# A four-layer graph network kernel: sorted edge 128 j + p of a group kept in table row 4 p + j

## The chip, the cores and the metric

One Trainium2 chip, one NeuronCore. The metric is the device time of one execution of the whole program in microseconds (us).

## What is computed

`reference` takes 50,000 nodes with 128 features and 25,000 edges (src random, dst sorted by value after a draw that favours low node numbers) and adds four message-passing layers to x, each on h = relu(layernorm(x)):

```
x = x + L0(h)   # two SAGE convolutions: mean of h[src] over dst, @ Wl, + h @ Wr + b
x = x + L1(h)   # messages h[src] * MLP(edge_attr_50), segment_sum over dst, MLP, plus h
x = x + L2(h)   # relu([h[dst], h[src], edge_attr_128, u] @ W1.T) summed over dst, then W2
x = x + L3(h)   # attention: softmax over the edges of one src, values summed over src, @ Wout + b
```

A segment sum over dst (L0 to L2) or over src (L3) is what orders the work: edges are put in sorted order, and a running sum along the sorted edges, reset where the key changes, gives at the last edge of each node the sum for that node.

## The kernel before

The program is a chain of stages with a barrier after each (`end_phase`, L201): set-up, a count of the edges of each destination (L353), a counting sort by destination (`sort_edges`, L518), a stage that reads the sorted keys back into columns (`sorted_columns`, L654), the two convolutions (L747, L1012), `first_layer` (L1290), `second_layer` (L1679), `scores` with the second counting sort, by source (L1967), `softmax_by_source` (L2255) and `third_layer` (L2405). The edges are padded to 25,088, that is NG = 49 groups of ROWS = 512. Each of the six large stages is one software pipeline over the 49 groups: `ring_loop` (L42) emits for each engine a list of (lag, function), and engines wait for each other by semaphores with counted values; the order of the list is the order on the engine.

**How a group lies.** A tile is [128 partitions, J = 4, 128 features]. The kernel before puts the edge with sorted position 4 p + j of its group at partition p, column j. Such a tile is one contiguous piece of a DRAM table (`block_rows`, L185, "(p j) d"). The running sums are taken along 512 edges in transposed form [128 features, 512 edges], in sorted order. So a transposed tile j has to land in the columns j, 4 + j, 8 + j, ... of its PSUM bank: `in_order` (L194) makes that view, with a step of 4 fp32 elements (16 bytes), `tile_columns` (L198) takes it or the contiguous one by a flag, and `turn_tiles` (L220) issues the four transposes. Where summed columns are later used as the stationary operand of a product that gives rows again, `in_order` picks every fourth column of a [128, 512] tile in SBUF.

**Products with such a stationary operand**, 4 or 8 matmuls in a group, each of which the profile shows as two passes (a weight load on PEld and a matmul on PE, since operands are fp32): L992 (first convolution, 8 passes, each pair followed by two passes of L994 whose operand is contiguous), L1275 with L1277 in the same manner (second convolution), L1615 (`first_layer`, 8 passes), L1953 and L1954 (`second_layer`, 16), L2232 and L2233 (`scores`, 16, with 256 moving columns), L2521 (`third_layer`, 8). L1008 (`products`) is the same kind of product with a contiguous operand.

**Row numbers.** `x_table` carries for each node the table row of its last edge (written at L560 from `node_cols`, computed by DVE at the head of `sort_edges`, L587 to L601, ahead of the sort's pipeline). Later stages gather by it (`gather`, L228: four indirect DMAs issued by POOL).

**The last two stages.** `softmax_by_source` computes for each edge sorted by source the row of `out` that it writes (row_f, L2333 to L2336), and stores it as add_rows (L2305). `third_layer` loads values, factors, masks and these rows (L2436 to L2452) on SP, DVE scales and scans, PE multiplies (L2521), DVE adds (L2504) and POOL scatters 4 x 128 rows to `out` (L2461), with two buffers of o.

## Time and profile before

| what | value |
|---|---|
| median of 3 runs | 4507.86 us (4493.95 to 4528.06) |
| the profiled execution's own time | 4478.81 us |
| its span, first to last instruction | 4477.1 us |
| PE, matmul | 2895.6 us busy (65%), 13162 instructions |
| PEld, weight load | 2173.3 us busy (49%) |
| DVE | 2953.1 us busy (66%) |
| ACT | 1690.9 us busy (38%) |
| POOL | 2522.1 us busy (56%) |
| mean granted TensorE clock | 0.79 |

The profile is one execution. No engine is busy for more than two thirds of the span, but the span is a chain of stages with different limits, so that these shares say little by themselves; each stage is read by its own window. A matmul's duration in the profile contains its latency and overlaps its neighbours; how fast passes follow each other is read from the starts in the timeline.

### The profile page before, as it was taken

To read this page: it belongs to the slowest core of one execution; us is meant where nothing else is said; L and a number is where in the kernel's file an instruction comes from. 1 tells how busy PE (TensorE), PEld (TensorE's weight loads), DVE (VectorE), ACT (ScalarE), POOL (GpSimd) and SP (SyncE) were. 2 spreads that over 40 slices of the span, in tenths; PEclk is the share of its full clock that TensorE was granted. 3 is DMA by queue.
4 is the path that set the end of the run, shared out by engine and by line. 5 is a ranking of instruction groups with operands and counts; after the bars stand their busy time and mean duration, and the time that the engine had idled before them with its cause. 6 is when DMAs were issued, how large, how long until landed. Compare 5 with 4: busy or idle time off the path is not lost. (4 is left out here: it accounts for less than half of the span.)

```text
span 4477.1 us, 61536 instructions
## 1 busy us (share of the span) xinstructions
PE 2895.6 (65%) x13162; PEld 2173.3 (49%) x13162; DVE 2953.1 (66%) x7205; ACT 1690.9 (38%) x4176; POOL 2522.1 (56%) x2374
## 2 busy tenths in 40 slices
PE   4377732555555777767777757787857777773354
PEld 1133212555555677745555545565535555552343
DVE  6577733555554999968778767888845566554654
ACT  0011103444543666647777742333323343331000
POOL 0244423555554888857777746777744445441477
PEclk9677865777777888878888878888869899886555
DMA  9533397555555999967777755666522333223454
GB/s 177 134 112 111 113 65 79 160 160 159 160 160 161 325 342 344 345 217 242 246 238 248 252 197 165 196 197 186 193 87 92 94 97 95 92 92 42 122 161 135
DMA packets 709702, 760.29 MB, mean 170 GB/s; under 512 B 235382, under 2 KB 455468, under 8 KB 709626
## 3 DMA queue, kind: packets, MB, share of 16 engines
q1 hardware_dynamic: 615322, 608.95, 46.4%
q0 software_dynamic: 69056, 150.30, 10.5%
q10 hardware_dynamic: 25248, 0.20, 0.6%
q8 instruction: 26, 0.43, 0.0%
q14 instruction: 50, 0.41, 0.0%
HBM read 428.11 MB, written 356.75 MB: 175 GB/s over the span
## 5 line engine op out<-in xcount | busy, mean ns | idle before, releaser
L230 POOL DMA_INDIRECT l_hs<-h_table,l_idx x392 | 401.7, 1025 | 282.9 <-PE bank L222 112.5
L230 POOL DMA_INDIRECT sc_xs<-x_table,sc_idx x196 | 194.2, 991 | 330.6 <-issue 310.1
L230 POOL DMA_INDIRECT c_xs<-x_table,c_idx_a x196 | 185.2, 945 | 346.1 <-DMA x_dst<-c_xd 172.5
L573 POOL DMA_INDIRECT sorted_edges<-sort_edge_in,sort_place_u x196 | 200.8, 1024 | 266.7 <-ACT sort_place_u L635 220.3
L992 PE MATMUL bank<-w_L_gnn_W1l,c_sums 128*128 128x128 f32 x392 | 135.3, 448 | 306.5 <-ACT c_hd_t L944 195.3
L476 PE MATMUL bank<-sort_table,sort_hi_turned 98*128 98x512 f32 x392 | 246.2, 761 | 126.0 <-DVE sort_picked_cols L448 126.0
L476 PE MATMUL bank<-sc_table,sc_hi_turned 98*128 98x512 f32 x392 | 224.0, 700 | 136.5 <-DVE sc_picked_cols L448 136.4
L2461 POOL DMA_INDIRECT out<-l_o,l_row x196 | 216.5, 1104 | 168.0 <-DVE l_o L2504 111.5
L1797 POOL DMA_INDIRECT out<-l_ot,l_out_idx x196 | 227.3, 1160 | 66.7 <-issue 58.2
L992 PEld LDWEIGHTS bank<-w_L_gnn_W1l,c_sums 128*128 128x128 f32 x392 | 109.7, 329 | 317.4 <-issue 317.0
L230 POOL DMA_INDIRECT c_ys<-y_table,c_idx x196 | 201.5, 1028 | 86.8 <-issue 47.6
L727 DVE BATCH_NORM_STATS2 c_stats<-c_xd 128x6 f32<-128x256 f32 x98 | 37.4, 423 | 309.4 <-DMA c_xd<-x_table,c_idx_b 309.4
L2064 POOL DMA_INDIRECT by_source<-sc_line,sc_place_u x196 | 190.7, 973 | 81.4 <-issue 58.8
L230 POOL DMA_INDIRECT c_xd<-x_table,c_idx_b x196 | 185.2, 945 | 59.7 <-issue 59.7
L1275 PE MATMUL bank<-w_L_gnn_W2l,c_sums 128*128 128x128 f32 x392 | 133.7, 436 | 130.5 <-DVE c_sums L1152 130.5
L1675 DVE TENSOR_TENSOR_SCAN sc_hd_t<-sc_mask,sc_end_cols,bank 128x512 f32<-128x512 bf16 x49 | 62.7, 1280 | 235.1 <-PE bank L222 235.1
L476 PEld LDWEIGHTS bank<-sort_table,sort_hi_turned 98*128 98x128 f32 x392 | 85.2, 232 | 243.3 <-DVE sort_picked_cols L448 189.4
L1008 PE MATMUL bank<-w,l_hn_t 128*128 128x128 f32 x784 | 115.0, 293 | 128.8 <-DVE l_x L1502 128.8
L1953 PE MATMUL bank<-w,l_hd_t 128*128 128x128 f32 x392 | 134.7, 437 | 97.4 <-DVE l_sums L1823 97.4
L448 DVE CUSTOM_DVE_ANT_0 sort_picked<-bank,sort_onehot_lo 128x512 f32<-128x512 f32 x196 | 131.2, 687 | 85.2 <-PE bank L476 85.2
L476 PEld LDWEIGHTS bank<-sc_table,sc_hi_turned 98*128 98x128 f32 x392 | 73.1, 208 | 231.7 <-DVE sc_picked_cols L448 195.3
L448 DVE CUSTOM_DVE_ANT_0 sc_picked<-bank,sc_onehot_lo 128x512 f32<-128x512 f32 x196 | 131.6, 690 | 72.4 <-PE bank L476 71.7
(338 smaller groups left out, 9650.8 us busy)
## 6 DMA issues: line engine op xcount, KB each, us to landing
c_xn<-x SPq DMA_DIRECT2D x196, 256.0 KB, 6.3
x_table<-l_x SPq DMA_DIRECT2D x147, 256.0 KB, 4.3
x_table<-x SPq DMA_DIRECT2D x14, 1792.0 KB
y_table<-c_yn SPq DMA_DIRECT2D x98, 256.0 KB, 4.8
c_yn<-y_table SPq DMA_DIRECT2D x98, 256.0 KB
h_table<-c_hn SPq DMA_DIRECT2D x98, 256.0 KB, 6.9
x_bare<-c_xhn SPq DMA_DIRECT2D x98, 256.0 KB, 7.0
l_xn<-x_bare SPq DMA_DIRECT2D x98, 256.0 KB, 2.8
```

What stands on the lines that cost most here:

```text
L230: pool.indirect_dma_start(into[:, s, j, :], None, table_ap, bass.IndirectOffsetOnAxis(ap=idx[:, s, j:j + 1], axis=0)).then_inc(done, 16)
L448: dve.tensor_tensor_reduce(t["picked"][:, a % 2, :], row_banks[a % n][:, :], t["onehot_lo"][:, s, a, :], 1.0, 0.0, ALU.mult, ALU.add, t["p ...
L476: pe.matmul(row_banks[a % n][:, :], t["hi_turned"][:, s, a * P:(a + 1) * P], t["table"][:, s, :], start=True, stop=True).then_inc(q["row_m ...
L573: pool.indirect_dma_start(sorted_edges, bass.IndirectOffsetOnAxis(ap=place_u[:, s, a:a + 1], axis=0), edge_in[:, s, a, :], None).then_inc( ...
L992: pe.matmul(o, in_order(sums[:, s, :], j), weights["L0_gnn_W1l"][:, :], start=True, stop=False)
L1008: last = pe.matmul(bank[:, j * D:(j + 1) * D], left[:, j * P:(j + 1) * P], right, start=True, stop=True)
L1275: pe.matmul(o, in_order(sums[:, s, :], j), weights["L0_gnn_W2l"][:, :], start=True, stop=False)
L1675: return dve.tensor_tensor_scan(into[:, ::-1], mask[:, 1:ROWS + 1][:, ::-1], bank[:, ::-1], e["cols"][:, bass.ds(g, 1)], ALU.mult, ALU.max)
L1797: pool.indirect_dma_start(out, bass.IndirectOffsetOnAxis(ap=out_idx[:, s, j:j + 1], axis=0), ot[:, s, j, :], None).then_inc(written[s], 16)
L1953: pe.matmul(o, in_order(hd_t[:, s, :], j), w_2[:, 0, :], start=True, stop=False)
L2064: pool.indirect_dma_start(by_source, bass.IndirectOffsetOnAxis(ap=place_u[:, s, j:j + 1], axis=0), line[:, s, j, :], None).then_inc(placed ...
L2461: pool.indirect_dma_start(out, bass.IndirectOffsetOnAxis(ap=row[:, s, j:j + 1], axis=0), o[:, s % 2, j, :], None).then_inc(written[s % 2], 16)
```

## The change

Sorted position 128 j + p of a group is now kept at partition p, column j. The edge tiles still lie in the tables as one contiguous piece, so this position is table row 4 p + j.

- `in_order` is gone, `tile_columns` returns columns j * 128 to (j + 1) * 128: each transposed tile is written in contiguous PSUM columns, and each stationary operand is contiguous in SBUF.
- Tiles that are read from DRAM arrays in sorted order (keys, edge attributes, the lines sorted by source, factors) are read with "(j p)" for "(p j)". Rows of attributes and lines were single pieces before and are now; the 4 x 8 factors of one partition, one piece of 128 bytes before, are four of 32 bytes.
- The row number of a node's last edge is computed from the sorted position: three integer operations and two additions more on DVE (position and 127, shifted left by 2; position shifted right by 7, and 3; position and -512).
- `out` rows of the third layer: stored once in sorted order, read back as [98, 2, 128], turned by two transposes on PE, copied to `last_row` by ACT. In `third_layer` ACT then copies 4 columns for each group in place of a DMA load by SP.

```diff
-        def in_order(ap, j):
-            return ap.rearrange("d (p j) -> d j p", j=J)[:, j, :]
-        def tile_columns(ap, j, turned_order):
-            return in_order(ap, j) if turned_order else ap[:, j * P:(j + 1) * P]
+        def tile_columns(ap, j):
+            return ap[:, j * P:(j + 1) * P]
...
-        def turn_tiles(pe, bank, t, turned_order):
+        def turn_tiles(pe, bank, t):
             for j in range(J):
-                last = pe.transpose(tile_columns(bank, j, turned_order), t[:, j, :], ident[:, :])
+                last = pe.transpose(tile_columns(bank, j), t[:, j, :], ident[:, :])
...
-                                pe.matmul(o, in_order(sums[:, s, :], j), weights["L0_gnn_W1l"][:, :], start=True,
+                                pe.matmul(o, tile_columns(sums[:, s, :], j), weights["L0_gnn_W1l"][:, :], start=True,
...
                             sp.dma_start(attr[:, s, :, :], sorted_edges[bass.ds(g * ROWS + 1, ROWS), D:D + EDIM]
-                                         .rearrange("(p j) c -> p j c", j=J)).then_inc(attr_landed[s], 16)
+                                         .rearrange("(j p) c -> p j c", j=J)).then_inc(attr_landed[s], 16)
...
-                        sp.dma_start(add_rows.rearrange("(p n) c -> p (n c)", p=P), row_u[:, :]).then_inc(stored, 16)
+                        sp.dma_start(last_rows.rearrange("t q -> (t q)").rearrange("(p n) -> p n", p=P), row_f[:, :]
+                                     ).then_inc(rows_stored, 16)
+                        sp.wait_ge(rows_stored, 16)
+                        sp.dma_start(row_t[:, :, :], last_rows.rearrange("(h t) q -> t h q", h=2)
+                                     ).then_inc(rows_back, 16)
...
+                            if n == 1:
+                                pe.wait_ge(rows_back, 16)
+                                for h in range(2):
+                                    last = pe.transpose(psum[2][:, h * (NT // 2):(h + 1) * (NT // 2)], row_t[:, h, :],
+                                                        ident[0:NT // 2, 0:NT // 2])
...
-                        def load_row(g, k, s, first):
-                            if not first:
-                                wait_on_sync(sp, written[s % 2], 16 * J * (2 * k + s // 2 - 1))
-                            sp.dma_start(row[:, s, :], add_rows[bass.ds(g * ROWS, ROWS), :]
-                                         .rearrange("(p j) c -> p (j c)", j=J)).then_inc(row_landed[s], 16)
-                        ring_loop(sp, NG, 4, [(0, load), (1, load_row)])
+                        ring_loop(sp, NG, 4, [(0, load)])
...
+                        def rows_of(g, k, s, first):
+                            if not (first and s < 2):
+                                act.wait_ge(written[s % 2], 16 * J * (2 * k + s // 2))
+                            act.activation(row[:, s % 2, :], last_row[:, bass.ds(g * J, J)], ACT.Copy
+                                           ).then_inc(row_ready, 1)
```

What DVE has at the head of `sort_edges` between the memset of `sort_node_cols` and the first one-hot of the sort's pipeline, before (hist is the count of edges by destination, `sort_base` the first sorted position of each):

```order
L585 MEMSET sort_node_cols 98x512x2
L587 TENSOR_SCALAR sort_node_has<-hist 98x512
L588 SCALAR_TENSOR_TENSOR sort_node_cols<-sort_base,hist 98x512
L591 TENSOR_TENSOR sort_node_cols<-sort_node_cols,sort_node_row 98x512
L594 TENSOR_TENSOR sort_node_cols<-sort_node_cols,sort_node_has 98x512
L597 TENSOR_TENSOR sort_node_cols<-sort_node_cols,sort_node_row 98x512
L599 TENSOR_SCALAR sort_node_has<-hist 98x512
L601 RECIPROCAL sort_node_cols<-sort_node_has 98x512
L345 TENSOR_TENSOR sort_onehot_hi<-iota_lo,hi 128x392
```

And now, at the same place:

```order
L587 MEMSET sort_node_cols 98x512x2
L589 TENSOR_SCALAR sort_node_has<-hist 98x512
L590 SCALAR_TENSOR_TENSOR sort_node_i<-sort_base,hist 98x512
L593 TENSOR_SCALAR sort_node_part<-sort_node_i 98x512
L595 TENSOR_SCALAR sort_node_part<-sort_node_i 98x512
L597 TENSOR_SCALAR sort_node_part<-sort_node_i 98x512
L600 TENSOR_TENSOR sort_node_end<-sort_node_part 98x512
L603 TENSOR_TENSOR sort_node_end<-sort_node_end,sort_node_part 98x512
L606 TENSOR_TENSOR sort_node_end<-sort_node_end,sort_node_row 98x512
L609 TENSOR_TENSOR sort_node_end<-sort_node_end,sort_node_has 98x512
L612 TENSOR_TENSOR sort_node_cols<-sort_node_end,sort_node_row 98x512
```

Four instructions on these 98 x 512 numbers have become nine, of which only the last writes into `sort_node_cols`, where an element's neighbour is 16 bytes away; the others write tiles of their own, without gaps. All stand ahead of the first one-hot.

The DMAs that SP issues in `softmax_by_source` (sm_) after the masks, and for the first three groups of `third_layer` (l_), before:

```order
L2305 DMA add_rows<-sm_row_u 128x196
L2307 DMA factors_of<-sm_factors 128x1568
...
L2436 DMA l_vx<-by_source 128x4x256
L2440 DMA l_f<-factors_of 128x32
L2444 DMA l_mask<-same_src 128x512
L2436 DMA l_vx<-by_source 128x4x256
L2440 DMA l_f<-factors_of 128x32
L2444 DMA l_mask<-same_src 128x512
L2451 DMA l_row<-add_rows 128x4
```

And now:

```order
L2324 DMA last_rows<-sm_row_f 128x196
L2327 DMA sm_row_t<-last_rows 98x2x128
L2330 DMA factors_of<-sm_factors 128x1568
...
L2466 DMA l_vx<-by_source 128x4x256
L2470 DMA l_f<-factors_of 128x4x8
L2474 DMA l_mask<-same_src 128x512
L2466 DMA l_vx<-by_source 128x4x256
L2470 DMA l_f<-factors_of 128x4x8
L2474 DMA l_mask<-same_src 128x512
```

The store of the rows is followed by a load of the same numbers, both ahead of the store of the factors; in `third_layer` one DMA of each group is gone from SP's queue and the factors' load has a third dimension.

## Rows read from the trace of the kernel before

**Rows 1.** Windows: busy us of each engine by stage, granted clock (PEclk), DMA share, GB/s.
```profile
1948.00:2660.00 712.00, 517.92 (x2430) 373.78 (x2430) 541.75 (x980) 483.32 (x885) 498.85 (x438) 0.85 0.68 232
3262.00:4073.00 811.00, 612.70 (x2553) 430.59 (x2553) 452.74 (x1376) 296.16 (x788) 387.35 (x396) 0.88 0.29 90
```
**Rows 2.** Second layer, 2750 to 3200 us: POOL's busy time (window), then its waits.
```profile
2750.00:3200.00 450.00, 346.12 (x314) 0.88 0.61 193
POOL l_hs L230 <- issue: 56.3, 157, 2.3
POOL out L1797 <- issue: 47.9, 157, 0.3
```
**Rows 3.** Third layer, 4195 to 4440 us: POOL's busy time, then its waits.
```profile
4195.00:4440.00 245.00, 190.41 (x171) 0.52 0.58 163
POOL out L2461 <- issue: 49.7, 155, 2.8
```
**Rows 4.** Second convolution, 1500 to 1900 us: DVE's busy time.
```profile
1500.00:1900.00 400.00, 390.74 (x740) 0.83 0.98 344
```
**Rows 5.** Waits of DVE in the first convolution: us, times, longest.
```profile
DVE c_stats L727 <- DMA c_xd<-x_table,c_idx_b: 309.4, 49, 7.9
DVE c_y L859 <- PE bank L994: 9.9, 2, 6.8
```
**Rows 6.** Waits of DVE in the first layer and, last row, in the scores stage.
```profile
DVE l_x L1466 <- PE bank L1615: 22.2, 44, 0.8
DVE sc_hd_t L1675 <- PE bank L222: 235.1, 48, 5.7
```
**Rows 7.** Timeline of PE: start us, us, what, of eight passes with 128 moving columns.
```profile
1986.83 2.03 PE L1615 MATMUL bank<-w_L_gnn_Wn,l_z_t 128*128 128x128 f32 x8
1998.62 2.05 PE L1615 MATMUL bank<-w_L_gnn_Wn,l_z_t 128*128 128x128 f32 x8
2006.70 1.06 PE L1008 MATMUL bank<-w,l_hn_t 128*128 128x128 f32 x8
2661.38 1.91 PE L1008 MATMUL bank<-w,l_hn_t 128*128 128x128 f32 x8
```
**Rows 8.** Windows of PE: busy us, then granted clock, at those and one step's places.
```profile
1986.80:1988.70 1.90, 1.90 (x10) 1.00 0.00 0
1998.60:2000.40 1.80, 1.80 (x10) 0.50 0.05 14
2661.40:2665.20 3.80, 2.92 (x14) 0.50 0.59 217
2302.90:2306.30 3.40, 3.40 (x16) 0.50 0.30 72
2306.30:2316.50 10.20, 6.90 (x38) 1.00 0.87 307
```
**Rows 9.** Timeline of PE: projections in scores (two rows), and a product with 512 columns.
```profile
3623.60 0.61 PE L2232 MATMUL bank<-w_kv,sc_hd_t 128*128 128x256 f32 x2
3627.31 1.05 PE L1008 MATMUL bank<-w_L_gnn_Wq,sc_hs_t 128*128 128x128 f32 x8
609.83 1.98 PE L476 MATMUL bank<-sort_table,sort_hi_turned 98*128 98x512 f32 x4 [0.85 <-DVE sort_picked_cols L448]
```
**Rows 10.** Timeline of DVE at the head of the sort.
```profile
151.85 0.69 DVE L421 TENSOR_TENSOR sort_base<-sort_sum,hist 98x512 f32<-98x512 f32 x1
153.31 0.49 DVE L425 TENSOR_SCALAR sort_base<-sort_base,sort_off 98x512 f32<-98x512 f32 x1
155.27 1.07 DVE L588 SCALAR_TENSOR_TENSOR sort_node_cols<-sort_base,hist 98x512 f32<-98x512 f32 x1
```
**Rows 11.** Groups of PE instructions of one form: busy us, mean ns | idle before.
```profile
L222 PE MATMUL bank<-ident,c_hs 128*128 128x128 f32 x196 | 29.9, 276 | 20.8 <-ACT c_hs L736 20.8
L222 PE MATMUL bank<-ident,c_hd 128*128 128x128 f32 x196 | 29.9, 276 | 0.0
```
**Rows 12.** Timeline of PE in the softmax: first product of round two and its wait.
```profile
4122.00 0.38 PE L2395 MATMUL bank<-ident,sm_edge_in 128*8 128x128 f32 x1 [7.86 <-DVE sm_edge_in L2354]
```

More of the change, by code:

```diff
@@ new lines, in _ @@
+                        dve.wait_ge(nodes_vec, 7)
+                        dve.tensor_tensor(node_end[:, :], node_end[:, :], node_row[:, :], ALU.subtract
+                                          ).then_inc(nodes_vec, 1)
+                        dve.wait_ge(nodes_vec, 8)
+                        dve.tensor_tensor(node_end[:, :], node_end[:, :], node_has[:, :], ALU.mult
+                                          ).then_inc(nodes_vec, 1)
+                        dve.wait_ge(nodes_vec, 9)
+                        dve.tensor_tensor(node_cols[:, :, 0], node_end[:, :], node_row[:, :], ALU.add
@@ L671, in _ @@
                     def _(sp):
-                        tiles = sorted_edges[1:EDGES + 1, ES_KEY:ES_KEY + 2].rearrange("(g p j) c -> p j g c", p=P, j=J)
+                        tiles = sorted_edges[1:EDGES + 1, ES_KEY:ES_KEY + 2].rearrange("(g j p) c -> p j g c", p=P, j=J)
                         for j in range(J):
@@ L1578, in turn_attr @@
                             for j in range(J):
-                                last = pe.matmul(in_order(psum[0][0:EDIM, :], j), attr[:, s, j, :], ident[:, :],
+                                last = pe.matmul(tile_columns(psum[0][0:EDIM, :], j), attr[:, s, j, :], ident[:, :],
                                                  start=True, stop=True)
@@ L1614, in multiply @@
                             for j in range(J):
-                                last = pe.matmul(psum[5][:, j * D:(j + 1) * D], in_order(z_t[:, s % 2, :], j),
+                                last = pe.matmul(psum[5][:, j * D:(j + 1) * D], tile_columns(z_t[:, s % 2, :], j),
                                                  weights["L1_gnn_Wn2"][:, :], start=True, stop=True)
@@ L2264, in softmax_by_source @@
             rows_ready = sem("sm_rows_ready")
+            rows_stored = sem("sm_rows_stored")
+            rows_back = sem("sm_rows_back")
+            rows_turned = sem("sm_rows_turned")
+            rows_copied = sem("sm_rows_copied")
             factors_ready = sem("sm_factors_ready")
@@ L2287, in softmax_by_source @@
                 row_f = tile("row_f", [P, NT])
-                row_u = tile("row_u", [P, NT], U32)
+                row_t = tile("row_t", [NT // 2, 2, P])
                 with nc.Block() as block:
@@ L2387, in _ @@
                     def _(act):
+                        act.wait_ge(rows_turned, 1)
+                        act.activation(last_row[:, :], psum[2][:, 0:NT], ACT.Copy).then_inc(rows_copied, 1)
                         act.wait_ge(diff_done, 1)
@@ L2393, in _ @@
                         for n in range(4):
+                            if n == 1:
[3 more added lines that the diff above has]
+                                                        ident[0:NT // 2, 0:NT // 2])
+                                last.then_inc(rows_turned, 1)
                             pe.wait_ge(ask, n + 1)
@@ L2423, in third_layer @@
                 f = tile("f", [P, 2, J, HEADS])
-                row = tile("row", [P, 4, J], U32)
+                row = tile("row", [P, 2, J], U32)
                 mask = tile("mask", [P, 2, ROWS], BF16)
```

91 lines of the change are left out of this document (51 added, 40 removed).

## The prediction, made before the changed kernel was run

> **What bounds the kernel now.** I read the granted clock first (0.79 on the page), then the windows by stage, then in each stage the waits, and last the timeline of PE, to see how fast its passes follow each other. The reader is to see that an engine with a high share in one stage is not the same as in the next, and that PE, on which nearly the whole change acts, paces only two of the six large stages.
>
> In the second layer POOL is never free: of 450 us it is busy for 346.1, and the rest is the fixed 0.3 us ahead of each indirect DMA (56.3 + 47.9 = 104.2, together 450.3) [rows 2]. In the third layer the same, 190.4 + 49.7 = 240.1 of 245 [rows 3]. In the second convolution DVE is busy for 390.7 of 400 us [rows 4]. In the first convolution DVE waits 49 times, 309.4 us in all, for gathered rows, and for PE in L992/L994 twice, 9.9 us [rows 5]. That leaves the first layer (712 us), where no engine exceeds 542 us and DVE waits for the product L1615 in 44 of 49 groups, 22.2 us in all, and the scores (811 us), where PE has 613 us and DVE waits 235 us for a transpose that stands on PE behind the projections [rows 1, 6]. There a shorter product moves the end of a group.
>
> **The change part by part.**
>
> Stationary operands. Eight passes whose operand is read with a step of 16 bytes take 2.03 us at the full clock and 2.05 us at the half clock; eight with a contiguous operand take 1.06 us at the full clock and 1.91 at the half [rows 7]; the clocks of three of these are the 1.00 and 0.50 (2.4 and 1.2 GHz) of [rows 8], and the 1.06 us stand in the same form against 1.91 at 0.50. So a strided operand has one price whatever the clock, some 0.23 us a pass, and making it contiguous is worth 0.97 us for 8 passes at the full clock but only 0.14 us at the half.
> The Trainium skill (SBUF — State Buffer, Door 1: The DMA port swizzle) says that fp32 elements 4 or more apart each fall in another 16-byte line, and that every such access pays. By that rule alone the price would be the same at either clock, 47.5 us in the first layer below rather than 7; the trace agrees at the full clock, and shows that the half clock hides most of it.
>
> - First layer, L1615, 8 passes a group. In the step shown the clock is at 0.50 for the 3.4 us that begin as L1615 begins (at 2302.9) and at 1.00 for the rest [rows 8]; PE has just waited for DVE ahead of it. So I take the half-clock price: 49 x 0.14 = -7 us. Ends: 0, and 49 x 0.97 = -47.5 us, were it all at the full clock.
> - Scores, L2232 and L2233, 16 passes a group with 256 columns. They take 3627.31 - 3623.60 = 3.71 us, 0.232 a pass, at full clock. Now the columns are the limit: 4 passes of 512 columns take 1.98 us, of which the last one's latency is about 0.27, so 0.427 each; 256 columns are half of it, 0.214 [rows 9]. That saves 0.018 x 16 = 0.29 us a group at the full clock, none at the half. A mean clock of 0.88 [rows 1] is the full clock for 76% of the time: 49 x 0.29 x 0.76 = -11 us. Ends 0 and -14.
> - First convolution: the product is hidden by the gathers; 0, at best -10 (DVE's wait) [rows 5]. Second convolution: hidden by DVE, 0. If that cover were gone, 49 x 0.14 = 7 us would show. Second layer: 16 passes, up to 1.9 us a group at the full clock, 95 us in the stage, the largest saving on PE of all; POOL's eight indirect DMAs hide it, so 0. Third layer: clock 0.52 [rows 3], 0.14 us a group, hidden by POOL, 0; ends 0 and -5 us, the part of 245 in which POOL was not at work.
>
> Transposes that now write contiguous PSUM columns: those of c_hs wrote with a step, those of c_hd did not, and both have 276 ns [rows 11]. I take 0.
> A rule of the Trainium skill speaks for a gain (PSUM — Partial Sum Buffer, Specifications (TRN2)): PSUM lines are of 8 bytes, and a non-contiguous pattern slows matmuls significantly. The rows show no difference; since the profile models the ends of matmuls, it stays as a rival below.
>
> Head of the sort. DVE's four instructions (1.07 us is the first, with its 16-byte step [rows 10]; 4 x 1.07 = 4.3) stand ahead of the first one-hot, and nothing else has work then. Nine replace them: the first and four additions or products at 0.69 (L421, contiguous), three integer operations at 0.49 (L425), and one into the strided tile at 1.07: 3.45 + 1.47 + 1.07 = 6.0 us. Cost +1.7 us. Integer arithmetic in this form is not in the trace: were all nine at 1.07, +5.3; were the eight contiguous ones all at 0.49, +0.7.
>
> Softmax. DVE loses one short cast. The store, the load back, two transposes and ACT's copy run beside DVE's scans; PE meets the new wait only ahead of round two, where it has 7.86 us of idle time before DVE asks [rows 12]. 0. If the rows came later than DVE's request, DVE would wait for PE, by some us; I keep +5 as the end.
>
> Third layer. SP issues 49 DMAs less. ACT, idle here before, makes 49 small copies on the same event for which DVE waits ahead of its 0.7 us L2504, so they are ready first. The factors come in 4 x 128 pieces for 128; the load is issued a whole group ahead. 0, ends -5 and +5. What is queued behind ACT's wait for `written` is only its next copy.
>
> Loads with "(j p)": as many pieces of the same size from the same lines, the factors excepted. 0. Gathers read the same rows in another order among the four of a group: 0, with +-10 us as the ends, since nothing in the trace shows such a pair.
>
> Sum: 1.7 - 7 - 11 = -16.3 us on the profiled execution's 4478.8 us, 4462.5. That execution is 29 us below the median of 4507.9; on the median the sum gives 4491.6, rounded to 4491, -0.4%.
>
> **The rivals.**
>
> A. *The clock comes up in the first layer.* With short passes PE is denser, and L1615 falls in the stretch with the full clock. For: the full-clock stretch ends just where L1615 begins [rows 8], so a small shift does it. Against: PE idles ahead of it in the same way. 47.5 in place of 7: 4491 - 41 = 4450.
>
> B. *The step keeps its length.* The low stretch of 3.4 us returns once in a step of 13.6 us [rows 8]. What a shorter step gains, it loses as the low stretch slides onto work that is dearer at the half clock. Then first layer and scores give nothing: 4507.9 + 1.7 = 4510.
>
> C. *The clock falls more* (slower than before). PE does the same work in less time, so more of each step is idle, and the low clock also covers the two products with 512 columns behind L1615 (L1594, L1607). They are four passes of 0.427 at the full clock and twice that at the half: 1.7 us a group, 83 us if in all 49, 4491 + 83 = 4574; in half of them 4532. From 10 of 49 groups on it eats the whole gain. For: the clock of this stage is 0.85 already. Against: passes at the half clock hardly get shorter.
>
> D. *Strided PSUM writes did cost*, in ends that the profile doesn't show. Two turned tiles a group on the path in the first layer and two in the scores; if each was late by its own four starts, 0.44 us: 4 x 0.44 x 49 = 86 us, 4405. Against: [rows 11].
>
> The change doing nothing to PE at all is ruled out by the two rates in [rows 7].
>
> **How the numbers follow.** Forecast 0.48, A 0.18, B 0.21, C 0.09, D 0.04. A measurement of this kernel can tell about 1% from no change (its runs before lie within 0.8%), 45 us. Faster by over 1% is A, D and the lower edge of the forecast: 0.25. Slower is C less its small cases: 0.07. Within 1%: 0.68. The range takes in A and B and the spread of a median: 4440 to 4525.
>
> **What would show it.** Right: L1615, L1953, L1954 and L2521 at the pace of L1008 at the same clock; stage windows of the second and third layers and second convolution unchanged within 5 us though PE is less busy by about 50 us in the second layer; first layer shorter by about 7 us, scores by about 11; the sort's first one-hot 1.7 us later. Wrong: POOL idle in the second layer with the stage shorter (its bound was not POOL); the first layer shorter by 30 us or more (A); a granted clock well below 0.85 there with a longer stage (C); unchanged length of both (B); a change in the wait for c_xd in the first convolution (the order of gathered rows matters).

## The result, and the profile after

The changed kernel takes 4574.01 us (median of 4 runs, 4564.94 to 4585.36), the kernel before on the same chip 4504.09 (4 runs, 4493.95 to 4528.06): ratio 1.0149, 95% interval 1.0101 to 1.0196. It is 1.5% slower, where -0.4% was forecast. Its profiled execution took 4577.49 us with a span of 4575.8, 98.7 us more than the span before.

The totals of the page show that PE did get its gain: 81 us less busy for matmuls (2895.6 before), 135 less for weight loads (2173.3 before). But VectorE is 63 us more busy (2953.1 before), with 4 instructions more recorded:

```profile
PE 2814.7 (62%) x13164; PEld 2038.3 (45%) x13164; DVE 3016.2 (66%) x7209; ACT 1697.0 (37%) x4226; POOL 2525.6 (55%) x2374
```

Windows of the two stages that PE paces, with as many PE instructions as those of [rows 1] (x2430 and x2553); columns as there:

```profile
1987.00:2717.00 730.00, 507.47 (x2430) 363.19 (x2430) 599.43 (x982) 482.60 (x887) 501.14 (x438) 0.84 0.66 227
3324.00:4171.00 847.00, 650.23 (x2553) 426.79 (x2553) 450.72 (x1368) 295.56 (x787) 387.01 (x396) 0.82 0.29 86
```

In the scores PE is busy for 650 us in place of 613, for the same passes of which sixteen a group had become shorter, and the granted clock is 0.82 in place of 0.88. In the first layer the clock is the same to 0.01 and PE is busy for 10 us less; VectorE is busy for 58 us more in as many instructions (982 against 980). The two stages thus show different signs, and are followed apart.

The stages, measured from each one's first instruction to the next one's (first and second layer, scores: POOL's first gather of the stage; the rest in the same manner):

| stage | before | after | difference |
|---|---|---|---|
| count of destinations | 129.2 | 142.3 | +13.1 |
| head of the sort | 12.7 | 14.1 | +1.4 |
| sort | 449.3 | 452.4 | +3.1 |
| rest of the sort (store of node columns) | 61.6 | 78.1 | +16.5 |
| first convolution | 715.0 | 716.1 | +1.1 |
| second convolution | 535.6 | 539.9 | +4.3 |
| first layer | 718.6 | 736.2 | +17.6 |
| second layer | 599.4 | 604.3 | +4.9 |
| scores | 823.9 | 859.8 | +35.9 |
| softmax | 76.8 | 77.4 | +0.6 |
| third layer | 286.2 | 286.6 | +0.4 |

The +13.1 and +16.5 stand in parts that move data by DMA with code that the change leaves alone; they are looked at below.

In the second layer POOL is never free, as before [rows 2]: 343.17 + 60.2 + 46.6 = 450.0 of 450 us. Its window, columns as above:

```profile
2807.00:3257.00 450.00, 306.60 (x1476) 203.19 (x1474) 368.34 (x966) 141.48 (x382) 343.17 (x310) 0.92 0.61 193
```

and POOL's waits in it (us in all, times, longest):

```profile
POOL l_hs L229 <- issue: 60.2, 156, 2.6
POOL out L1812 <- issue: 46.6, 153, 0.3
```

VectorE's waits in the first layer, then in the scores. The wait for the product that the change shortened (L1630) is nearly gone (6.1 us in 4 groups; 22.2 in 44 before [rows 6]), and the stage is longer all the same. VectorE's wait for the node products (L1023) has grown by nearly as much as this one shrank, to 50.0 us from 35.3. The wait for the transpose in the scores is as it was (235.1 in [rows 6]):

```profile
DVE l_x L1517 <- PE bank L1023: 50.0, 48, 1.6
...
DVE l_x L1481 <- PE bank L1630: 6.1, 4, 5.3
...
DVE sc_hd_t L1690 <- PE bank L221: 239.0, 48, 5.6
DVE sc_picked L447 <- PE bank L475: 105.6, 100, 1.6
```

The wait for the node products in the kernel before:

```profile
DVE l_x L1502 <- PE bank L1008: 35.3, 48, 1.6
```

**Where the scores' time went.** Three windows of the changed kernel, one behind the other: the first kv products of a step, the rest until the clock falls, and from there to the next step's kv products. The granted clock is the last column but two:

```profile
3634.10:3636.70 2.60, 2.60 (x8) 2.05 (x7) 0.86 (x3) 0.00 (x0) 0.89 (x1) 0.50 0.31 107
3636.70:3646.90 10.20, 7.71 (x43) 5.44 (x41) 6.17 (x18) 3.86 (x11) 3.46 (x4) 1.00 0.30 82
3646.90:3651.60 4.70, 3.59 (x5) 1.53 (x6) 2.27 (x9) 2.17 (x5) 3.48 (x5) 0.50 0.23 76
```

and the timeline of PE in the step ahead of them:

```profile
3625.86 1.88 PE L475 MATMUL bank<-sc_table,sc_hi_turned 98*128 98x512 f32 x4
...
3630.54 3.78 PE L475 MATMUL bank<-sc_table,sc_hi_turned 98*128 98x512 f32 x4 [2.79 <-DVE sc_picked_cols L447]
...
3634.11 1.06 PE L2247 MATMUL bank<-w_kv,sc_hd_t 128*128 128x256 f32 x2
```

L475, the look-up of table rows for the sort, is four passes with 512 columns, then a wait for VectorE's picks, 2.79 us here, then four more. The first four take 1.88 us, those behind the wait 3.78: the clock comes down during the wait, stays at 0.50 for them and for the first six or seven of the sixteen kv passes, and is back 2.6 us into the kv products. In the kernel before, at the same stretch of the run, it is at 1.00 for 13.9 us of a step, wait included, low for 3.4 of the next 3.7 us, over the last two of those passes and the first kv passes, and at 1.00 again to the next step's end:

```profile
3623.60:3637.50 13.90, 10.29 (x52) 7.77 (x51) 8.64 (x28) 5.66 (x16) 7.01 (x9) 1.00 0.31 96
3637.50:3641.20 3.70, 3.70 (x9) 2.31 (x8) 1.56 (x5) 0.36 (x1) 2.73 (x3) 0.54 0.31 113
3641.20:3654.60 13.40, 9.85 (x49) 7.00 (x48) 8.35 (x25) 6.02 (x16) 5.79 (x6) 1.00 0.29 89
```

The four passes behind the wait in that step of the kernel before take 2.79 us, not 3.78, though the wait is longer, 3.21 us:

```profile
3636.48 2.79 PE L476 MATMUL bank<-sc_table,sc_hi_turned 98*128 98x512 f32 x4 [3.21 <-DVE sc_picked_cols L448]
```

Counted over the stage's 48 steps: 37 after, 13 before, are of the long kind (about 17.2 us, all four passes behind the wait at half clock); the others, but for a shorter last one, take 14.0 to 15.3 us after and 14.7 to 15.6 before. So 24 steps more of the long kind, by some 2 us each, are 48 us, less what the others got shorter. The means are 16.58 and 15.79 us.

**Where the first layer's time went.** VectorE's two operations with two SBUF inputs in the kernel before, as groups (count, then busy us, mean ns of one, idle before):

```profile
L1458 DVE TENSOR_TENSOR_SCAN l_sums<-l_mask,l_sums,l_msg_t 128x512 f32<-128x512 bf16 x48 | 143.4, 2987 | 4.6 <-DVE l_msg_t L1451 3.6
L1505 DVE SCALAR_TENSOR_TENSOR l_x<-l_x,l_xn 128x512 f32<-128x512 f32 x96 | 83.7, 871 | 3.3
```

and the same two in the changed kernel:

```profile
L1520 DVE SCALAR_TENSOR_TENSOR l_x<-l_x,l_xn 128x512 f32<-128x512 f32 x92 | 167.5, 1820 | 3.2
...
L1473 DVE TENSOR_TENSOR_SCAN l_sums<-l_mask,l_sums,l_msg_t 128x512 f32<-128x512 bf16 x48 | 125.8, 2621 | 4.6 <-DVE l_msg_t L1466 3.6
```

The x add has 0.69 us in most groups and 4.5 to 6.1 in some: 4 of 98 before, 24 after. The timeline of POOL and VectorE at one of these, after:

```profile
2298.54 1.28 POOL L1441 TENSOR_TENSOR l_xh<-l_xh,b_L_gnn_bn 128x512 f32<-128x512 f32 x1
...
2299.54 4.48 DVE L1520 SCALAR_TENSOR_TENSOR l_x<-l_x,l_xn 128x512 f32<-128x512 f32 x1
...
2299.77 2.48 POOL L1445 TENSOR_TENSOR l_xn<-l_xn,k 128x512 f32<-128x512 f32 x2
...
2302.21 1.26 POOL L1455 TENSOR_TENSOR l_on<-l_x,b_L_gnn_bout 128x512 f32<-128x512 f32 x1
```

The add begins inside POOL's run of four adds (2298.54 to 2303.47) and ends 0.55 us behind it, which is about the 0.69 that it takes alone. The run is over then because POOL's fifth add reads the x that VectorE is writing, and waits for it. In the usual step of the kernel before, the x add is over before the run begins, and the run falls on the scan instead (2.4 to 3.4 us for 1.28), later in the step; in the changed kernel half of the scans meet none of it, 25 of 48 at 1.28 to 1.29 us. There are two kinds of step here: about 13.6 us, and about 16 us. Over 14.6 us are 4 of 48 before and 10 after.

### The profile page after: what moved, and what is told of

Same layout as the page of the kernel before. It is cut to its first block and busy times, and to the rows that moved or that the text cites. A ratio compares the mean times of both kernels' runs of the same rounds, so it can differ in the third digit from the quotient of the medians.

```text
span 4575.8 us, 61491 instructions
## 1 busy us (share of the span) xinstructions
PE 2814.7 (62%) x13164; PEld 2038.3 (45%) x13164; DVE 3016.2 (66%) x7209; ACT 1697.0 (37%) x4226; POOL 2525.6 (55%) x2374
## 5 line engine op out<-in xcount | busy, mean ns | idle before, releaser
L475 PE MATMUL bank<-sc_table,sc_hi_turned 98*128 98x512 f32 x392 | 257.8, 793 | 136.7 <-DVE sc_picked_cols L447 136.5
L475 PE MATMUL bank<-sort_table,sort_hi_turned 98*128 98x512 f32 x392 | 250.3, 772 | 123.4 <-DVE sort_picked_cols L447 123.4
L1023 PE MATMUL bank<-w,l_hn_t 128*128 128x128 f32 x784 | 131.6, 321 | 146.8 <-DVE l_x L1517 146.7
L1690 DVE TENSOR_TENSOR_SCAN sc_hd_t<-sc_mask,sc_end_cols,bank 128x512 f32<-128x512 bf16 x49 | 62.7, 1280 | 239.0 <-PE bank L221 239.0
L1290 PE MATMUL bank<-w_L_gnn_W2l,c_sums 128*128 128x128 f32 x392 | 111.2, 379 | 161.1 <-DVE c_sums L1167 160.6
L475 PEld LDWEIGHTS bank<-sort_table,sort_hi_turned 98*128 98x128 f32 x392 | 86.8, 236 | 242.7 <-DVE sort_picked_cols L447 187.3
L475 PEld LDWEIGHTS bank<-sc_table,sc_hi_turned 98*128 98x128 f32 x392 | 85.2, 241 | 245.2 <-DVE sc_picked_cols L447 200.3
L1023 PEld LDWEIGHTS bank<-w,l_hn_t 128*128 128x128 f32 x784 | 115.7, 227 | 158.6 <-issue 157.6
```

The source lines that it names most:

```text
L475: pe.matmul(row_banks[a % n][:, :], t["hi_turned"][:, s, a * P:(a + 1) * P], t["table"][:, s, :], start=True, stop=True).then_inc(q["row_m ...
L1023: last = pe.matmul(bank[:, j * D:(j + 1) * D], left[:, j * P:(j + 1) * P], right, start=True, stop=True)
L1290: pe.matmul(o, tile_columns(sums[:, s, :], j), weights["L0_gnn_W2l"][:, :], start=True, stop=False)
L1690: return dve.tensor_tensor_scan(into[:, ::-1], mask[:, 1:ROWS + 1][:, ::-1], bank[:, ::-1], e["cols"][:, bass.ds(g, 1)], ALU.mult, ALU.max)
```

## The experiments

Lengths of the two stages from each kernel's profile, and the whole, all in us. Ratios are to the kernel before on the same chip; its medians there were 4496 to 4504 us. A kernel without an interval was run once, for its profile.

| kernel | first layer | scores | whole | ratio, 95% interval |
|---|---|---|---|---|
| before | 718.6 | 823.9 | | |
| after | 736.2 | 859.8 | 4574.0 | 1.0149, 1.0101 to 1.0196 |
| after_again | 736.1 | 860.6 | 4573.0 | |
| kv_alone | 717.8 | 861.3 | 4529.5 | 1.0064, 1.0042 to 1.0087 |
| z_alone | 727.2 | 827.4 | 4511.3 | 1.0022, 1.0006 to 1.0038 |
| after_kv_strided | 735.2 | 819.9 | 4518.5 | 1.0036, 1.0017 to 1.0054 |
| after_all_strided | 736.8 | 820.9 | 4529.7 | 1.0062, 1.0025 to 1.0100 |
| l1_psum_alone | 718.9 | 827.5 | 4497.5 | |
| l1_load_alone | 722.6 | 821.0 | 4496.3 | |
| l1_psum_load | 722.2 | 820.8 | 4488.9 | |
| before_fill5 | 719.4 | 763.6 | 4441.8 | 0.9879, 0.9844 to 0.9915 |
| after_fill5 | 743.3 | 749.2 | 4448.9 | 0.9888, 0.9859 to 0.9917 |
| before_fill_both | 701.4 | 763.3 | 4430.2 | 0.9854, 0.9822 to 0.9885 |
| after_fill_both | 749.4 | 748.0 | 4472.8 | 0.9933, 0.9906 to 0.9959 |
| before_pool_wait | 709.7 | 814.1 | 4483.0 | 0.9961, 0.9934 to 0.9987 |
| after_pool_wait | 710.3 | 862.2 | 4535.4 | 1.0078, 1.0050 to 1.0107 |
| before_fill_wait | 685.5 | 763.9 | 4395.6 | 0.9769, 0.9740 to 0.9798 |
| after_fill_wait | 644.6 | 747.3 | 4358.1 | 0.9688, 0.9659 to 0.9717 |

### Which part of the change

Theory 1 laid both growths on the contiguous operands; theory 2 on the loads, the PSUM order or the execution. Four kernels, two with one part of the change alone and two that take a part of it back. They mix up the edges of a tile, and so do the three l1_ kernels further on: they serve for their times alone.

```diff
 kv_alone (from before)
-  pe.matmul(o, in_order(hd_t[:, s, :], j), w_kv[:, :], start=True, stop=False)
-  last = pe.matmul(o, in_order(attr_t[:, s, :], j), w_ekv[:, :], start=False, stop=True)
+  pe.matmul(o, hd_t[:, s, j * P:(j + 1) * P], w_kv[:, :], start=True, stop=False)
+  last = pe.matmul(o, attr_t[:, s, j * P:(j + 1) * P], w_ekv[:, :], start=False, stop=True)
 z_alone (from before)
-  last = pe.matmul(psum[5][:, j * D:(j + 1) * D], in_order(z_t[:, s % 2, :], j),
+  last = pe.matmul(psum[5][:, j * D:(j + 1) * D], z_t[:, s % 2, j * P:(j + 1) * P],
 after_kv_strided, after_all_strided (from after): the same lines, and all eight, with in_order again
```

> The kernel before, with only the stationary operands of the key and value products in the scores (L2232, L2233) read as contiguous columns; the edges of a tile are then taken in another order than the table has, so the scores belong to other edges. Theory 1 (shorter kv passes let PE idle more, the granted clock is then low in more of the table-row products and kv products of this stage, and a step grows): scores 824 us before become 850 to 865, the whole 25 to 40 us over before, clock of the stage down from 0.87 to about 0.81. Theory 2 (the stage's growth in the changed kernel came from its loads and PSUM order or from run to run, and the prediction's term for the operands stands): scores 810 to 824, the whole 0 to 14 us under before.

> The kernel before, with only the stationary operand of the first layer's last product (L1615) read as contiguous columns; rows of the node features then go to other edges. Theory 1 (this operand alone makes the step longer, through the clock or through what VectorE's next operations meet): first layer 718.6 us becomes 733 to 740, the whole 15 to 20 us over before. Theory 2 (the prediction's term): first layer 711 to 719, the whole 0 to 7 us under before, and the +17.6 us of the changed kernel come from elsewhere.

> The changed kernel, with the two kv stationary operands of the scores alone strided again (512-byte rows read 16 bytes apart, so the edges of a tile are misordered there). Theory 1: scores fall from 859.8 back to 820 to 830 us, the whole to 4535 to 4545. Theory 2: scores stay at 850 to 865, the whole within 10 us of the changed kernel's 4574.

> The changed kernel, with every stationary operand that the change made contiguous (both convolutions' sums, L1615's z_t, the second layer's two, kv's two, the third layer's sums) strided again; loads, table row numbers, PSUM order of the transposes, softmax and third layer stay changed, features of the edges of a tile are misordered. Theory 1: first layer and scores as before (719, 824), the whole 4504 to 4535, the rest being the count and the store of the node columns, which the two profiles show 13 and 16 us longer. Theory 2 (loads or PSUM order): the whole stays at 4560 to 4580.

The two kv operands are the whole of the scores' growth, from both sides: put alone into the kernel before, they make the stage 861.3 us, taken from the changed one, they make it 819.9. Where the clock is left alone, the stage takes 814 to 828 us in every kernel of the table with strided kv operands, 860 to 862 in every one with contiguous ones. The window of the stage in kv_alone is the changed kernel's to 0.3 us of PE's time, with the same granted clock; that of after_kv_strided is the one of before, to 2.2 us of PE's time. The whole went a little further down than expected there (4518.5, not 4535 to 4545). First kv_alone:

```profile
3278.00:4127.00 849.00, 649.91 (x2553) 427.69 (x2553) 453.01 (x1376) 296.49 (x789) 387.63 (x397) 0.82 0.29 86
```

then after_kv_strided:

```profile
3285.00:4100.00 815.00, 610.56 (x2553) 428.46 (x2552) 457.60 (x1382) 300.90 (x800) 392.30 (x400) 0.88 0.30 90
```

For the first layer neither theory holds. L1615's operand alone gives +8.6 us (19 long x adds), half of what theory 1 asked for, but all operands strided again leave the stage at 736.8 (15 long ones). So something else of the change lengthens it as well. Nor does the count of long x adds set the stage's length: in before, l1_load_alone (below), z_alone, after and after_all_strided, which last 718.6, 722.6, 727.2, 736.2 and 736.8 us, it is 4, 7, 19, 24 and 15. The count of steps over 14.6 us goes with the length: 4, 6, 7, 10 and 12. A long x add lengthens a step only in some places.

### The clock held in the scores

A run of products whose result nobody reads, in the wait for VectorE's picks, tells whether the clock is the cause or goes along with something else.

```diff
 after_fill5, before_fill5: pick_rows in scores, lookup_rows written out
+  if a == 2:
+      if not (first and g == 0):
+          pe.wait_ge(kv_ready, g)
+      for n in range(5):
+          pe.matmul(psum[3][:, 0:2 * D], ident[:, :], w_kv[:, :], start=True, stop=True)
```

> The changed kernel, with five products of 128x256 (ident by w_kv, ten passes, 2.2 us at full clock) put on PE between the second and the third table-row product of a group in the scores, where PE waits 3 us for VectorE's picks; their result is overwritten by the kv products. Theory 1 (the stage's +36 us is the granted clock falling behind that wait, so that the four table-row products and six of sixteen kv passes run at half clock in three steps of four): the clock stays full in most steps, a step goes from 17.2 to 14.3 to 14.9 us, scores 740 to 770 us instead of 860, the whole 4465 to 4490. Theory 2 (the step is set by something else, such as VectorE or the gathers, and the clock only shows it): scores 850 to 900 us, the whole 4565 or more.

> The kernel before with the same five products in the same place. Theory 1: steps of 15.0 (the strided kv operands keep 16 passes at 233 ns instead of 216), scores 765 to 795 us instead of 824, the whole 4445 to 4475; with the clock held the changed kernel's scores are then 15 to 35 us shorter than this one's, the sign that the prediction had. Theory 2: scores 824 or more, the whole 4500 or more.

Theory 1 holds; the whole of both kernels is lower than expected, by 16 and 3 us. With the products the granted clock is 1.00 in all 48 steps, and all of them are short: 14.0 to 14.5 us after, 14.3 to 14.7 before, but for the last. The scores lose 110 us in the changed kernel and 60 in the one before. The timeline of PE in after_fill5: ten extra passes, and the four passes behind the wait now take 1.99 us, not 3.78:

```profile
3640.01 2.32 PE L2269 MATMUL bank<-w_kv,ident 128*128 128x256 f32 x10
...
3643.00 1.99 PE L2272 MATMUL bank<-sc_table,sc_hi_turned 98*128 98x512 f32 x4 [0.67 <-DVE sc_picked_cols L447]
```

And at one clock the changed operands are the faster ones: 749.2 against 763.6 us, -14.4, which is the end that the prediction gave for the full clock (49 x 0.29 = -14). The expectation for after_fill5 gave 740 to 770; that for before_fill5 gave 765 to 795, which the measured 763.6 undercuts by 1. The first layer of after_fill5, which the products don't touch, is 743.3 us with 28 long x adds, 7 us over the changed kernel's.

### The first layer: PSUM order and load

```diff
 l1_psum_alone (from before)
-  last = pe.matmul(in_order(psum[0][0:EDIM, :], j), attr[:, s, j, :], ident[:, :],
+  last = pe.matmul(tile_columns(psum[0][0:EDIM, :], j, False), attr[:, s, j, :], ident[:, :],
-  turn_tiles(pe, psum[3], hs[:, s], True).then_inc(src_turned, 1)
+  turn_tiles(pe, psum[3], hs[:, s], False).then_inc(src_turned, 1)
 l1_load_alone (from before), attributes of the first layer
-  .rearrange("(p j) c -> p j c", j=J)).then_inc(attr_landed[s], 16)
+  .rearrange("(j p) c -> p j c", j=J)).then_inc(attr_landed[s], 16)
 l1_psum_load: both
```

> The kernel before, with only the first layer's transposes of edge attributes and of gathered rows (L1579, L1601) written to contiguous columns of PSUM (edges of a group misordered). Read for the first layer's length (before 718.6, changed 736.2, changed with all operands strided 736.8). Theory P (PSUM order shifts the step): 730 to 740 us, with 15 or more of VectorE's x adds (L1505) over 1.5 us. Theory L (the load): 717 to 720 us, with 4.

> The kernel before, with only the first layer's load of edge attributes as (j p), row 128 j + p of the group to partition p, so 512 pieces of 200 bytes in another order (edges of a group misordered). Theory L: first layer 730 to 740 us, with 15 or more of VectorE's x adds (L1505) over 1.5 us. Theory P: 717 to 720 us, with 4.

> The kernel before, with both the PSUM order of the first layer's edge transposes and its (j p) load of attributes, which alone left the stage at 718.9 and 722.6 us. If the two together are what the changed kernel has in this stage even with strided operands (736.8), it comes to 730 to 740; if the stage only falls into one of several step patterns by where it starts, it can stay at 718 to 725, with 4 to 8 of VectorE's x adds over 1.5 us.

Each of the three was profiled once. The PSUM order does nothing (718.9 for 718.6, which also rules out the prediction's rival D in this stage). The load adds 4.0 us, with three long x adds more than the 4 of before, at the start of the stage; both together add 3.6. Neither theory P nor theory L held: the +18 us are in neither of the two, nor in both together. Step by step, l1_load_alone has 15.7, 15.6, 14.5 us in its second to fourth step, where the kernel before has 14.0, 13.5, 13.6, and both then go through the same lengths to the end. In after_all_strided the sixteenth step is one of 16.2 us, and every eighth from there on; in the kernel before it has 13.5. Which of the two kinds a step is repeats from run to run (after and after_again 24 long x adds each; before and kv_alone 4 each), so it is no chance of the execution. What shift tips it in after_all_strided stays open.

### The clock held in the first layer too, and the collision taken away

```diff
 after_fill_both, before_fill_both: also, in first_layer on PE, ahead of the second node product
+  if not (first and g == 0):
+      pe.wait_ge(x_done, g)
+  for n in range(9):
+      pe.matmul(psum[5][:, 0:D], ident[:, :], weights["L1_gnn_Wn2"][:, :], start=True, stop=True)
```

> The changed kernel with the five products in the scores, and in the first layer nine products of 128x128 (ident by a weight, eighteen passes, 2.0 us at full clock) where PE waits 2.4 us for VectorE ahead of the second node product; their result is overwritten by L1630. Theory C (the first layer's extra length is also the granted clock's fall behind that wait, which meets the step at another place): every step at full clock, 12.8 to 13.6 us, first layer 670 to 710 us instead of 736 to 743, the whole 4380 to 4425. Theory D (it is VectorE's and POOL's adds falling on each other, whatever the clock): first layer 725 to 745 with the long x adds still there, the whole 4435 to 4455.

> The kernel before with the same products in both places. Theory C: first layer 675 to 712 us instead of 719, the whole 4400 to 4440; L1615 strided at 233 ns a pass costs at most 8 times 0.12 us a step, 47 us in all, over the changed kernel with the same products. Theory D: first layer within 10 us of 719, the whole 4430 to 4450.

Here C is the clock and D the collision of adds, not the prediction's rivals of these letters. Theory C holds for the kernel before: clock at 1.00 in 43 of 48 steps, most of them 12.7 to 13.4 us in place of 13.5 to 14.0, first layer 701.4; ten steps have a long x add. For the changed kernel it fails, and D has the mechanism but too small a size: 749.4 us, over its 725 to 745 and longer than with the clock left alone, with 43 of 98 x adds long; the whole, 4472.8, is over the 4435 to 4455 of D too. Now nearly every step has one and lasts 14.3 to 15.1 us, and in 28 of 48 the clock falls all the same, in spite of the products. The group of x adds in after_fill_both:

```profile
L1520 DVE SCALAR_TENSOR_TENSOR l_x<-l_x,l_xn 128x512 f32<-128x512 f32 x94 | 270.3, 2876 | 3.2
```

and one of these x adds in the timeline, with POOL's run:

```profile
2283.53 5.52 DVE L1520 SCALAR_TENSOR_TENSOR l_x<-l_x,l_xn 128x512 f32<-128x512 f32 x1
2283.57 1.27 POOL L1441 TENSOR_TENSOR l_xh<-l_xh,b_L_gnn_bn 128x512 f32<-128x512 f32 x1
...
2284.79 2.49 POOL L1445 TENSOR_TENSOR l_xn<-l_xn,k 128x512 f32<-128x512 f32 x2
...
2287.25 1.26 POOL L1455 TENSOR_TENSOR l_on<-l_x,b_L_gnn_bout 128x512 f32<-128x512 f32 x1
```

The last four kernels make POOL's run start only behind both x adds of the step:

```diff
 after_pool_wait, before_pool_wait; after_fill_wait, before_fill_wait with the products too
+  def after_adds(g, k, s, first):
+      wait_on_pool(pool, node_x_done, 2 * g + 2)
-  ring_loop(pool, NG, 4, [(2, fetch), (4, add_bias), (7, add_out)])
+  ring_loop(pool, NG, 4, [(2, fetch), (7, after_adds), (4, add_bias), (7, add_out)])
```

> The changed kernel, with one more wait on POOL in the first layer: its run of adds (L1441, L1445, L1455) starts only after both of VectorE's x adds (L1520) of the same step. Theory D (VectorE's add of two SBUF tiles lasts as long as POOL's run of adds when they start together, and only the steps in which this happens are long): all 98 x adds at 0.69 us, first layer 700 to 720 us instead of 736, the whole 15 to 35 us under the changed kernel's 4574. Rival (the long x adds only fill time in which VectorE would wait for PE or the clock anyway): first layer 730 to 745, the whole unchanged or longer, as POOL starts later.

> The kernel before with the same wait on POOL. Theory D: it has only four long x adds, so the first layer goes from 719 to 705 to 719 us, within 10 us of the changed kernel's with the same wait. Rival: the wait costs as much as in the changed kernel, 719 to 735.

> The changed kernel with the clock-holding products in both stages and the wait on POOL. Theory D: first layer 749 us becomes 680 to 702, with steps of 12.5 to 13.3 and full clock, scores 748 to 749 again, the whole 4405 to 4430, under both kernels. Rival: first layer 740 or more, the whole 4465 or more.

> The kernel before with the same three things. Theory D: first layer 690 to 703 us, not shorter than the changed kernel's, scores 763; the whole 4420 to 4440, 10 to 25 us over the changed kernel's with the same three things, so that the change is worth about what the prediction's terms for L1615 and kv say once clock and collision are out of the way. Rival: first layer 701 or more, the whole 4430 or more, under the changed kernel's.

Theory D holds. No x add is over 0.95 us in any of the four, and the changed kernel's excess in this stage is gone: 710.3 against 709.7 with the clock left alone. With the clock held and the x adds free of POOL's run it turns into a gain of 40.9 us, 644.6 against 685.5, and 16.6 us in the scores. Most steps of the first layer are then 12.1 to 12.2 us after and 12.8 to 13.4 before. The windows of after_fill_wait for the two stages:

```profile
1974.00:2610.00 636.00, 530.50 (x3306) 398.54 (x3307) 474.21 (x976) 476.88 (x882) 527.09 (x437) 0.96 0.77 259
3216.00:3950.00 734.00, 641.07 (x3043) 461.98 (x3043) 450.29 (x1367) 295.24 (x786) 387.60 (x396) 0.97 0.33 99
```

It leaves nothing out and is the fastest of all, 3.1% under the kernel before (0.9688); before_fill_wait, which has everything but the change, is 2.3% under it. Between these two the change is worth 37.5 us of the whole, less than the 57.5 of the two stages: the second layer is 7.6 us and the third 7.0 us longer with it. Both kernels are faster than expected, in the whole (4405 to 4430 and 4420 to 4440) and in the first layer (680 to 702 and 690 to 703). L1615's passes, from the first start to the last end of each eight, take 99.5 us in before_fill_wait and 52.7 in after_fill_wait, 46.8 less, so the passes alone could give the 40.9. But the scan's mean is 1905 ns against 2994 too, so less of POOL's run falls on it; what each gives was not taken apart.

### What belongs to the execution

> The changed kernel once more, for its second profile. If the count's copy (142 us against 129) and the store of the node columns (78 against 62) belong to the execution and not to the change, they come to 132 to 135 and 70 to 74 as in the other kernels, the whole to 4555 to 4570; scores 855 to 862 and first layer 733 to 740 again.

In the second profile of the changed kernel the count takes 136.2 us, the store of the node columns 73.3 (132 to 135 and 70 to 74 were expected, and 4555 to 4570 for the whole, which is 4573.0). Over the kernels of the table the count has 131.5 to 136.2 and the store 70.5 to 74.7, with the change and without, but for the two profiles first compared (129.2 and 61.6; 142.3 and 78.1). So of the 98.7 us between these two, nearly all of 29.6 are the execution's. The rest, 69, is about the 70 us between the medians. The sort proper moves between 446 and 465 us from execution to execution, with a mean of 454.8 with the change and 449.7 without, which was not traced.

## Why the prediction was wrong, point by point

- **What bounds each stage.** First and second convolution and second layer are as read: no more than 1.1, 4.3 and 4.9 us, though PE is busy for 385.4 us of the second layer in place of 454.9 (69.5 less, where about 50 was given). The second layer is longer in all kernels with the change (600.5 to 607.6, mean 603.7) than without (595.1 to 601.2, mean 598.9); its 4 us weren't traced. The third layer has 285.6 to 290.0 (mean 288.3) against 278.4 to 287.2 (mean 282.3): +6 us, just outside the -5 to +5, untraced too; POOL there waits more for VectorE (L2529, 15.2 us in 25 waits of the window, 4.9 in 16 before), and four times, 1.2 us in all, for ACT's copy of the rows, which was to be ready first.
- **Price of a strided operand.** Right: at 1.00 eight passes of L1630 take 1.06 us (the second row below), at 0.50 1.92, as [rows 7] had it for L1008 (1.91). In the scores passes with 256 columns follow each other by 216 ns, not 233, at the full clock, and by 427 at the half either way.

```profile
2026.65 1.92 PE L1630 MATMUL bank<-w_L_gnn_Wn,l_z_t 128*128 128x128 f32 x8
...
2338.98 1.06 PE L1630 MATMUL bank<-w_L_gnn_Wn,l_z_t 128*128 128x128 f32 x8
```

- **Scores, -11 us.** This is the step that failed by most: it measured +35.9. The price was right (-14.4 once the clock is held), but the term multiplied it by a granted clock of 0.88 taken over from before, as if it were a property of the stage. The clock moved with what PE did (0.88 to 0.82, and 1.00 in all 48 steps with the extra products): with the kv products 0.3 us shorter it fell ahead of the second half of the table rows in 24 steps more. Why the chip lowers it in one step and not in the next is not settled by these runs.
- **First layer, -7 us.** It measured +17.6. The step that failed is the path from L1615 to the end of a group, not the saving on PE, which was three times the term: the eight passes take 81.8 us in place of 103.4, summed over the groups, 21.6 less, since 11 of 49 groups take about the 1.06 us of the full clock. The wait that was to shrink did (22.2 to 6.1 us), and the stage did not follow it, since VectorE's x add met POOL's adds in 20 groups more. That POOL's wait behind the x adds takes the whole excess away shows this; what moved the x adds into POOL's run was not found. The prediction read waits and busy shares of VectorE, not the length of its instructions. The sign was in the trace of before: a scan of 2987 ns in this stage and of 1280 in the scores, in the same form but with an input in PSUM:

```profile
L1675 DVE TENSOR_TENSOR_SCAN sc_hd_t<-sc_mask,sc_end_cols,bank 128x512 f32<-128x512 bf16 x49 | 62.7, 1280 | 235.1 <-PE bank L222 235.1
```

- **Rival A** (47.5 us at the full clock) did not come about: the clock of the stage stayed, and L1630 has the full clock in 11 groups only. With the clock held and the x adds kept off POOL's run, the passes give 46.8 us and the stage 40.9, near its 47.5.
- **Rival B** (each step keeps its length) holds for neither stage.
- **Rival C** had the mechanism and not the place. It put the low clock on L1594 and L1607 in the first layer; these are as long as before (mean 678 and 601 ns, 671 and 602 before). It happened in the scores, on four passes with 512 columns that stand behind a wait, which the prediction did not look for there. "Against: passes at the half clock hardly get shorter" missed that those before the wait run at the full clock. Its 0.09 was far too little, and the range's upper end of 4525 left it out. That its 4574 is the measured number is chance. The groups of the two in the changed kernel:

```profile
L1609 PE MATMUL bank<-l_hid_t,w_L_gnn_We 128*128 128x512 f32 x98 | 58.3, 678 | 0.0
...
L1622 PE MATMUL bank<-l_sums,w_L_gnn_Wn 128*128 128x512 f32 x98 | 50.9, 601 | 0.0
```

- **Rival D and the transposes, 0.** Right: 276 ns as before, and l1_psum_alone unchanged.
- **Head of the sort, +1.7.** It measured +1.4, in every kernel with the change: the integer operations have 0.43 and 0.42 us, not the 0.49 taken.

```profile
169.21 0.43 DVE L593 TENSOR_SCALAR sort_node_part<-sort_node_i 98x512 int32<-98x512 int32 x1
169.56 0.42 DVE L595 TENSOR_SCALAR sort_node_part<-sort_node_i 98x512 int32<-98x512 int32 x1
```

- **Softmax, 0.** Right: 77.4 for 76.8. **Loads, 0:** the one tried alone cost 4 us in the first layer, through the steps that it tipped and not by itself; the gathers' +-10 was not tried.

## What to carry to other kernels

Where the clock of a stage is mixed, a saving on PE cannot be multiplied by the mean clock: look for what stands behind PE's longest wait in a step (here four passes with 512 columns), and price the case in which it goes to the half clock. To see what such a change is worth, hold the clock with products in that wait; here this gained more (-60 us before, -110 after, in one stage) than the change costs, and turned its sign in that stage (the whole was turned only once the collision was gone too). When a stage has a VectorE operation whose mean is twice its length elsewhere, look at what POOL does meanwhile before trusting any estimate of that stage.

## What the runs showed of the hardware

- An add on VectorE with two SBUF inputs (0.69 us alone) that begins with POOL's run of adds or in it lasts until the run is over: 5.52 and 4.48 us. Those with one input in PSUM (L1517, L1481) never show it: 54 of 147 overlap an add of POOL in the changed kernel's first layer, and none is over 0.70 us. The Trainium skill (SBUF — State Buffer, SBUF: two separate sides) says that whichever of such an operation and a GpSimd one that reads SBUF starts first has the shared ports for its whole instruction, and the other is blocked. The trace agrees that one waits for the other, with those 5.52 us beside 0.69. It differs in who waits, and for how long, and the measurement decides: the add at 2283.53 starts 0.04 us ahead of POOL's first one, which still takes its usual 1.27 us, and VectorE comes to its turn only behind four of POOL's.
- In the long steps of the scores PE's clock fell while PE waited 2.79 us for VectorE between two groups of passes, and came back during the products behind; ten passes of no use in that wait kept it at 1.00 in all 48 steps. A wait of 3.21 us in a step of the kernel before passed at 1.00, so the wait's length alone does not tell. The Trainium skill (TensorE: Matmul & The Clock Gate, HAM oscillation — how this bites in real kernels) tells of a loop whose waits for DMA bring the clock down once in every tile; here it was in 13 steps of 48 or in 37, and kv products 0.3 us shorter decided which.
- Steps of a pipeline with a mixed clock repeat from run to run and yet turn on small shifts: in the first layer +8.6, +0.3, +4.0 and +18.2 us came from edits that cost nothing themselves, or save time.
